# Two-layer graph network: reordered start of the second layer's first block

### Which function is being tuned?

```python
x = x + _L0_ffn_ref(...)                  # ends as two weighted expert rows per row, added to x
xn = _layernorm(x)
# mixer: h = _layernorm(xn, g, b); q, k, v = split(h @ w_qkv)
kv = jnp.sum(_l2norm(k) * v, axis=1)
# graph layers 1 (four heads, width 64) and 2 (one head):
h = (x @ W).reshape(n, heads, -1)
alpha_s = (h * a_src[None]).sum(-1)
alpha_d = (h * a_dst[None]).sum(-1)
```

### What does the change do?

Transfers: SyncE's order becomes first row tile, key weights, W1 and its two vectors, second row tile, value weights, counts, W2 and its two vectors, then the rest. The mixer's gain and shift are issued by ScalarE, on its own queue. W2 and its vectors have semaphores of their own.

First tile: TensorE's order was transposes 0, key 0, features 0, transposes 1, value 0; it becomes transposes 0, key 0, transposes 1, value 0, features 0. The order of the later tiles is as before. ScalarE stores tile 1's transposes before it takes the features of tile 0, and turns the counts into `absent` for tile 0 behind that.

Columns: VectorE makes the four steps of W1 where all eight stood; the four of W2 follow the peaks of tile 4 (the fifth), with `av` as scratch.

```diff
--- before.py
+++ after.py
@@ -1785,8 +1785,8 @@
     heads, width = HEADS1, HID // HEADS1
     got, weighed, raised, combined = ([k.sem(f"front_got{i}") for i in range(2)], *(
         k.sem(f"front_{n}") for n in ("weighed", "raised", "combined")))
-    loaded, affine, vectors, key_weights, value_weights, back, far_made = (
-        k.sem(f"front_{n}") for n in ("loaded", "affine", "vectors", "key_weights", "value_weights", "back", "far"))
+    loaded, loaded2, affine, vectors, vectors2, key_weights, value_weights, back, far_made = (
+        k.sem(f"front_{n}") for n in ("loaded", "loaded2", "affine", "vectors", "vectors2", "key_weights", "value_weights", "back", "far"))
     stats, aggregated, root4, root5, small, normal, turned, stored, dotted = (
         k.sem(f"front_{n}") for n in ("stats", "aggr", "root4", "root5", "small", "normal", "turned", "stored", "dotted"))
     features, kept, one, absents, run = (k.sem(f"front_{n}") for n in ("features", "kept", "one", "absent", "run"))
@@ -1815,20 +1815,17 @@
                     send(sp, YG[:, t % 2, :, :], made[:, t, :, :], got[t % 2])
 
                 fetch(0)
+                sp.dma_start(W[:], third(K_)).then_inc(key_weights, 16)
                 sp.dma_start(W1[:, :, 0:HID], chunks_of(a["L1_gnn_W1"])).then_inc(loaded, 16)
                 for i, v in enumerate(("L1_gnn_a_src1", "L1_gnn_a_dst1")):
                     sp.dma_start(av[:, i, :], a[v].rearrange("h d -> (h d)").rearrange("(a n) -> a n", a=1)
                                  .to_broadcast([128, HID])).then_inc(vectors, 16)
-                sp.dma_start(W[:], third(K_)).then_inc(key_weights, 16)
-                with nc.allow_non_contiguous_dma(reason="one gain or shift per partition"):
-                    for i, v in enumerate(("L1_mix_ln_in_g", "L1_mix_ln_in_b")):
-                        sp.dma_start(gc[:, i, :], a[v].rearrange("(k p) -> p k", p=128)).then_inc(affine, 16)
+                fetch(1)
                 sp.dma_start(V[:], third(V_)).then_inc(value_weights, 16)
-                fetch(1)
                 send(sp, k.CT, k.counts, back)
-                sp.dma_start(W2[:, :, 0:HID], chunks_of(a["L1_gnn_W2"])).then_inc(loaded, 16)
+                sp.dma_start(W2[:, :, 0:HID], chunks_of(a["L1_gnn_W2"])).then_inc(loaded2, 16)
                 for i, v in enumerate(("L1_gnn_a_src2", "L1_gnn_a_dst2")):
-                    sp.dma_start(av2[:, i, :], a[v].to_broadcast([128, HID])).then_inc(vectors, 16)
+                    sp.dma_start(av2[:, i, :], a[v].to_broadcast([128, HID])).then_inc(vectors2, 16)
                 for t in range(2, NT):
                     fetch(t)
                 sp.wait_ge(keys, NT)
@@ -1852,29 +1849,42 @@
                                            weights[:, c, h * HALF:(h + 1) * HALF], start=(c == 0), stop=(c == KD - 1))
                     mm.then_inc(ready, 1)
 
-                turn(0)
-                for t in range(NT):
+                def key(t):
                     pe.wait_ge(stored, t + 1)
                     if t == 0:
                         pe.wait_ge(key_weights, 16)
-                    if t >= 1:
+                    else:
                         pe.wait_ge(copied, t)
                     rows(t, W, 4, keys)
+
+                def value(t):
                     if t == 0:
-                        pe.wait_ge(dotted, 8)
+                        pe.wait_ge(value_weights, 16)
+                    else:
+                        pe.wait_ge(multiplied, t)
+                    rows(t, V, 6, values)
+
+                def feature(t):
+                    if t == 0:
+                        pe.wait_ge(dotted, 4)
                     if t >= 2:
                         pe.wait_ge(kept, t - 1)
                     for c in range(KD):
                         mm = pe.matmul(k.PS[0:PT, 2 + t % 2, 0:HID + 2 * heads], F[:, t % 2, c, :], W1[:, c, :],
                                        start=(c == 0), stop=(c == KD - 1))
                     mm.then_inc(features, 1)
+
+                turn(0)
+                key(0)
+                turn(1)
+                value(0)
+                feature(0)
+                for t in range(1, NT):
+                    key(t)
+                    feature(t)
                     if t + 1 < NT:
                         turn(t + 1)
-                    if t == 0:
-                        pe.wait_ge(value_weights, 16)
-                    if t >= 1:
-                        pe.wait_ge(multiplied, t)
-                    rows(t, V, 6, values)
+                    value(t)
 
             @block.scalar
             def _(act):
@@ -1896,19 +1906,15 @@
                                              ACT.Identity, bias=gc[:, 1, c:c + 1], scale=gc[:, 0, c:c + 1])
                     ins.then_inc(stored, 1)
 
-                act.activation(w1, w1, ACT.Exp).then_inc(raised, 1)
-                roots(0)
-                act.wait_ge(affine, 32)
-                store(0)
-                for t in range(NT):
-                    if t + 1 < NT:
-                        roots(t + 1)
+                def relate(t):
                     if t == 0:
                         act.wait_ge(back, BOTH)
                         act.wait_ge(far_made, 1)
                     if t >= 2:
                         act.wait_ge(run, heads * (t - 1))
                     act.activation(absent[:, t % 2, :], k.CT[:, t, :], ACT.Relu, scale=NEG, bias=far[:]).then_inc(absents, 1)
+
+                def key(t):
                     act.wait_ge(keys, t + 1)
                     if t >= 1:
                         act.wait_ge(multiplied, t)
@@ -1917,6 +1923,8 @@
                     act.wait_ge(squared, t + 1)
                     act.activation(halves(Kn[:]), pair, ACT.Copy).then_inc(copied, 1)
                     act.activation(rn[:, t:t + 1], ss[:, t:t + 1], ACT.Sqrt).then_inc(rooted, 1)
+
+                def take(t):
                     act.wait_ge(features, t + 1)
                     act.wait_ge(root5, t + 1)
                     hidden = k.PS[0:PT, 2 + t % 2, 0:HID + 2 * heads]
@@ -1924,6 +1932,25 @@
                                    ACT.Copy, scale=std5[:, t:t + 1])
                     act.activation(AS8[:, t, :], hidden[:, HID:HID + 2 * heads], ACT.Copy, scale=std5[:, t:t + 1])\
                         .then_inc(kept, 1)
+
+                act.activation(w1, w1, ACT.Exp).then_inc(raised, 1)
+                with nc.allow_non_contiguous_dma(reason="one gain or shift per partition"):
+                    for i, v in enumerate(("L1_mix_ln_in_g", "L1_mix_ln_in_b")):
+                        act.dma_start(gc[:, i, :], a[v].rearrange("(k p) -> p k", p=128)).then_inc(affine, 16)
+                roots(0)
+                act.wait_ge(affine, 32)
+                store(0)
+                roots(1)
+                key(0)
+                store(1)
+                take(0)
+                relate(0)
+                for t in range(1, NT):
+                    if t + 1 < NT:
+                        roots(t + 1)
+                    relate(t)
+                    key(t)
+                    take(t)
                     if t + 1 < NT:
                         store(t + 1)
 
@@ -1988,18 +2015,26 @@
                             dve.scalar_tensor_tensor(out=row, in0=absent[:, t % 2, :], scalar=a_s, in1=row,
                                                      op0=ALU.subtract, op1=ALU.min).then_inc(run, 1)
 
+                over = lambda v, n: v.rearrange("p (o n) -> p o n", o=1).to_broadcast([128, n, HID])
+
                 def columns():
 
-                    dve.wait_ge(loaded, 32)
-                    dve.wait_ge(vectors, 64)
                     wide = prod[:, 0:KD * HID].rearrange("p (c n) -> p c n", c=KD)
-                    slim = prod[:, KD * HID:(KD + 2) * HID].rearrange("p (c n) -> p c n", c=2)
-                    over = lambda v, n: v.rearrange("p (o n) -> p o n", o=1).to_broadcast([128, n, HID])
                     link = Chain(dve, dotted)
+                    dve.wait_ge(loaded, 16)
+                    dve.wait_ge(vectors, 32)
                     for i in range(2):
                         link(dve.tensor_tensor(wide, W1[:, :, 0:HID], over(av[:, i, :], KD), ALU.mult))
                         link(dve.tensor_reduce(W1[:, :, HID + heads * i:HID + heads * (i + 1)],
                                                wide.rearrange("p c (h d) -> p c h d", h=heads), AX.X, ALU.add))
+
+                def columns2():
+
+                    slim = av[:]
+                    link = Chain(dve, dotted, 4)
+                    dve.wait_ge(loaded2, 16)
+                    dve.wait_ge(vectors2, 32)
+                    for i in range(2):
                         link(dve.tensor_tensor(slim, W2[:, :, 0:HID], over(av2[:, i, :], 2), ALU.mult))
                         link(dve.tensor_reduce(W2[:, :, HID + i:HID + i + 1], slim.rearrange("p c (o n) -> p c o n", o=1), AX.X, ALU.add))
 
@@ -2013,13 +2048,17 @@
                 combine(0)
                 normalise(0)
```

(10 more changed lines are left out.)

### Where does the old version spend its time?

One profiled execution on the slowest core, in us unless ns is written; L12 is line 12 of the kernel. 1 busy time (PEld: TensorE's weight loads), 2 busy tenths in 40 slices (PEclk: granted clock), 3 DMA queues, 4 the chain that ended last, 5 costly groups with the idle time before them and its releaser, 6 DMA issues. The chain is left out here.

```text
span 1932.3 us, 19217 instructions
## 1 busy us (share of the span) xinstructions
PE 1668.4 (86%) x6394; PEld 1011.1 (52%) x6395; DVE 971.6 (50%) x1934; ACT 671.2 (35%) x1255; POOL 364.5 (19%) x310
## 2 busy tenths in 40 slices
PE   3969999699899996799994599997989799968698
PEld 2646666366565553466662366653433255735364
DVE  6635555799983224021111576646765544546222
ACT  2445555564332110111111234316765642322111
POOL 0577774000000000344431000000000000000354
PEclk9989999899999997899997799998988898979799
DMA  6210001200303333644436311010000100044654
GB/s 153 49 33 2 2 2 4 66 1 1 80 1 105 106 111 110 198 122 130 121 116 204 80 32 48 1 52 0 1 1 1 49 1 0 1 147 143 186 172 128
DMA packets 89438, 133.44 MB, mean 69 GB/s; under 512 B 49116, under 2 KB 61392, under 8 KB 89108
## 3 DMA queue, kind: packets, MB, share of 16 engines
q1 hardware_dynamic: 54446, 84.74, 15.0%
q0 software_dynamic: 34912, 47.66, 9.5%
HBM read 101.82 MB, written 34.03 MB: 70 GB/s over the span
## 5 line engine op out<-in xcount | busy, mean ns | idle before, releaser
L1572 POOL DMA_INDIRECT moe_ring<-normal_rows,LT x40 | 48.5, 1213 | 985.9 <-DVE LT L1515 938.4
L272 POOL DMA_INDIRECT edge_list<-KEY,EPOS x160 | 196.8, 1230 | 115.9 <-issue 56.8
L1634 PE MATMUL PS<-moe_W,moe_ring 128*125 x480 | 166.6, 498 | 3.0 <-ACT moe_ring L1696 3.0
L1656 PE MATMUL PS<-moe_W,moe_ring 128*125 x480 | 161.7, 487 | 2.1 <-ACT moe_ring L1706 2.1
L339 PE MATMUL PS<-dst_hot,src_hot 125*125 125x500 bf16 (+1 forms) x630 | 124.7, 356 | 20.2 <-DVE dst_hot L467 20.2
L806 PE MATMUL PS<-XN_layer,gcn_block 125*125 125x384 f32 x400 | 134.9, 494 | 0.0
L1634 PEld LDWEIGHTS PS<-moe_W,moe_ring 128*125 128x125 f32 x480 | 89.0, 192 | 60.8 <-issue 8.8
L1754 DVE TENSOR_TENSOR moe_ring<-PS,moe_ring 125x768 f32<-125x768 f32 x40 | 38.3, 958 | 160.7 <-PE PS L1656 160.7
L1656 PEld LDWEIGHTS PS<-moe_W,moe_ring 128*125 128x125 f32 x480 | 87.0, 188 | 57.4 <-issue 2.8
L339 PEld LDWEIGHTS PS<-dst_hot,src_hot 125*125 125x125 bf16 x630 | 84.2, 143 | 61.2 <-DVE dst_hot L467 23.7
L467 DVE TENSOR_SCALAR dst_hot<-iota_nodes,edge_ends 125x1250 bf16<-125x1250 f16 x210 | 114.8, 547 | 0.0
(11 more groups left out here) (365 smaller groups left out, 2898.2 us busy)
## 6 DMA issues: line engine op xcount, KB each, us to landing
moe_W<-in_L_ffn_w_fc SPq DMA_DIRECT2D x8, 1152.0 KB, 7.8
moe_W<-in_L_ffn_w_proj SPq DMA_DIRECT2D x8, 1152.0 KB, 14.3
moe_W<-in_L_ffn_W SPq DMA_DIRECT2D x8, 1152.0 KB, 11.0
normal_rows<-moe_rt_Z SPq DMA_DIRECT2D x20, 336.0 KB
front_YG<-y_rows SPq DMA_DIRECT2D x10, 672.0 KB
mixer_W<-in_L_mix_w_qkv SPq DMA_DIRECT2D x2, 2304.0 KB, 12.3
X<-in_x SPq DMA_DIRECT2D x5, 672.0 KB
gcn_features<-open_HS SPq DMA_DIRECT2D x5, 672.0 KB
```

What stands on the lines that cost most here:

```text
L272: pool.indirect_dma_start(out=k.edge_list, out_offset=bass.IndirectOffsetOnAxis(ap=k.EPOS[:, c:c + 1], axis=0), in_=k.KEY[:, c:c + 1], in_ ...
L1634: mm = pe.matmul(k.PS[0:PT, 2 + j % 2, 0:F0], XT[:, c, :], W1[:, bass.ds(e, 1), c, :].rearrange("p o n -> p (o n)"), start=(c == 0), stop= ...
L1656: mm = pe.matmul(k.PS[0:PT, 5 + h, 0:HALF], GT[:, c, :], W2[:, bass.ds(e, 1), c, h * HALF:(h + 1) * HALF].rearrange("p o n -> p (o n)"), s ...
```

### What were the times without the change?

| | |
|---|---|
| median of 3 runs | 1934.11 us (1930.81 to 1935.25) |
| the profiled execution | 1934.07 us, span 1932.3 us, granted clock 0.932 |
| TensorE busy | 1668.4 us (86%) |
| VectorE / ScalarE / GpSimd busy | 971.6 us (50%) / 671.2 us (35%) / 364.5 us (19%) |
| `front` in the trace | about 1033 to 1275 us |

### Faster or slower?

Run time went down by 1.3%.

The kernel after takes 1908.89 us, median of four runs (1907.69 to 1914.17), against 1934.68 us before in the same comparison: ratio 0.9872, 95% interval 0.9853 to 0.9891, which is 25.8 us less. The profiled execution is the slowest of the four: 1914.17 us, span 1912.4 us, granted clock 0.933.

The account below looks back on a forecast made before the run. TensorE was taken to bound the block once it runs, its start held by VectorE's wait for the second layer's last vector. 24 us gained less 2 given back: 1934.1 - 22 = 1912 us, range 1906 to 1920.

Parts of the forecast that it names:

- its sum: Whole kernel: 24 us gained at the second key product, 2 us given back, 1934.1 - 22 = 1912 us.
- The timings of the sum: Block's start: column steps near 1048 to 1056, tile 1's transposes near 1062, second key product near 1074 or 1075, not 1098.36.
- The give-back: Ahead of tile 2's transposes: counts decide the first peaks and VectorE brings those transposes late, 2 us of the 24 lost.
- The feared case: Block's start: gains' small packets and W1 land some 25 us later, tile 0 starts near 1076, 1938 us; slower 0.02.
- The second layer's columns at the fifth tile: Tile 5: the moved columns cost about 2.8 us of VectorE, which has slack there, and nothing on TensorE.
- The stages behind shift by the gain: Program behind the block: later stages move earlier by the block's gain, in a net 22 us.

### Why was the prediction right, and where one step was not?

Forecast 1912 us, range 1906 to 1920; measured 1908.9. "The block" is the stretch from the issue of the first row tile's load to the end of the last value product. In one profiled execution of each kernel it went from 234.1 to 210.6 us.

**The cause.** Before the change VectorE stood 29.17 us, until 1073.95, for the last vector of the second graph layer, a transfer behind some 10.8 MB in one queue (by the shapes in the code), because one function made the extra columns of both graph layers ahead of the first feature product. TensorE waited 23.06 us for it. The feature products of this block use only the first layer's columns. Moving the second layer's columns to the fifth tile, and nothing else, shortened the block by 18.0 of the 23.5 us and gave 1922.43 us. Putting them back at the start of the kernel after took away all of the gain: 1933.65 us, ratio 1.0003. It was the wait, not the work: with all eight steps left at the start and only their transfers (0.5 MB) issued early, the steps cost TensorE no wait at the features, and the kernel took 1921.3 us. The Trainium skill, "DMA: Bandwidth & Descriptors", section "Queues, rings and completion order", says that each DMA engine takes the descriptors of one ring in their order. The trace agrees: the second layer's vectors, 0.26 MB, issued near 1049 behind the weights and the counts, were there some 24 us later, and issued early, behind 2.1 MB, within 7.1 and 8.7 us.

**The second wait.** The other 5.5 us of the block were a wait that the first had covered. ScalarE made the first tile's mask from the counts (an input of the graph layer's running minimum, the peaks) ahead of taking that tile's key product and features, and so ahead of storing tile 1's transposes, which the second key product needs; with only the columns moved it stood 9.89 us for the counts, and TensorE 6.45 us for ScalarE's store of tile 1. The prediction did not name this wait; its sum came out all the same, because the change removes it too, by the new order on ScalarE. It carries the rest of the gain: the columns moved and the mask made behind the store, with transfers and products left as they were, gave a block of 209.7 us and 1911.7 us in all, against 210.6 and 1908.9 for the whole change. The new order of transfers and the new order of products are then worth nothing that these runs can show. With the columns moved and the mask made late in all four kernels, the block takes 210.6 us with both new orders, 209.7 with neither, 212.1 with the new transfers alone and 214.3 with the new products alone, each in one execution. So with the new product order the transfer order is needed.

**The timings of the sum.** The first layer's column steps were to start near 1048 and end near 1056; they did at 1046.80 and 1053.9. The transposes of tile 1 were put near 1062 and came at 1059.87, as the block also began 1.8 us earlier in this execution. The features were to take 2.83 us, at the full clock. So they did, at a granted clock of 1.00, against 5.36 us at a granted clock of 0.54 behind the old 23 us gap, which is nearly the lower of the two levels. The Trainium skill, "TensorE: Matmul & The Clock Gate", Part 1 (the clock gate), says that the array runs at 2.4 GHz when it has been busy and at 1.2 GHz when it has been idle; the two lengths of the same product agree. The second key product was put near 1074 in place of 1098.36, 24 us earlier; it came at 1070.98, and counted from the block's own start 39.9 us in place of 65.5, a gain of 25.6.

**The give-back: right in size, wrong in its first cause.** I gave 2 us back, because the counts would now decide the first peaks, and VectorE, which has the value step and tile 2's normalisation behind them, would bring tile 2's transposes late. 1.86 us came back, as a gap ahead of those transposes, and they did wait for VectorE. That the size fits is partly luck, as I had no row for it. And the counts did not set the peaks in this kernel: ScalarE had waited 7.54 us for TensorE's feature product, took the features and only then made the mask, at 1071.71, with no wait for the counts. The first peaks (L2012) waited 13.26 us for that mask (L1915; lines of the kernel after):

```profile
1071.18 0.47 ACT L1931 ACTIVATE hx<-PS,front_std 125x256 f32<-125x256 f32 x1 [7.54 <-PE PS L1873]
...
1071.71 1.33 ACT L1915 ACTIVATE front_absent<-CTb,front_far 125x1250 bf16<-125x1250 uint16 x1
1073.08 3.21 DVE L2012 TENSOR_SCALAR RUN<-front_absent,AS 125x1250 f32<-125x1250 bf16 x4 [13.26 <-ACT front_absent L1915]
```

The counts were close behind: with the first features made ahead of tile 1's transposes, ScalarE waited 6.46 us for them until 1071.16, and the gap ahead of tile 2's transposes grew to 3.41 us.

**The gains on their own queue.** The feared case was that the mixer's gain and shift, loaded in 4-byte pieces on ScalarE's queue, would land some 25 us later beside the large transfers. It did not come: issued at 1031.18 and 1031.66 on ScalarE's queue, the two landed within 6.4 and 8.0 us, in place of 12.0 and 11.1 on the shared one, and issuing the second took 0.56 us in place of 4.68. No run here has this part alone.

**The second layer's columns at the fifth tile.** They were to cost VectorE about 2.8 us and TensorE nothing. They took 2.9 us, and TensorE was busy 40.00 of 40 us up to there and 50.00 of the 50 us behind.

**The stages behind shift by the gain.** Nearly. The block gave 23.5 us and the medians differ by 25.8, and in the profiled execution the rest of the program took 5.4 us longer than before. That rest varies from execution to execution: from the end of the block to the end of the span it took 663.1 to 672.5 us over the eight profiles, with the same instructions. Of the 5.4 us, 3.6 are there within 120 us behind the block, in the attention stage: the same VectorE instruction starts 113.7 us behind the block's end before the change and 117.3 us behind it after. Below are windows of 30 us from 50 us behind the block's end (stretch, length, busy of PE, PEld, DVE, ACT and POOL, granted clock, DMA share, GB/s), in the kernel before, in the kernel after, with the columns moved alone, and with the first products in the old order:

```profile
1317.00:1347.00 30.00, 26.98 (x77) 11.52 (x78) 20.52 (x18) 16.68 (x23) 0.00 (x0) 0.93 0.00 1
```

```profile
1291.70:1321.70 30.00, 25.65 (x66) 10.40 (x67) 21.44 (x19) 18.01 (x24) 0.00 (x0) 0.83 0.00 1
```

```profile
1298.20:1328.20 30.00, 26.99 (x66) 11.05 (x67) 20.04 (x18) 16.67 (x23) 0.00 (x0) 0.81 0.00 1
```

```profile
1293.40:1323.40 30.00, 27.71 (x82) 11.63 (x80) 19.69 (x19) 16.79 (x24) 0.00 (x0) 0.97 0.00 1
```

In the same 30 us TensorE issued 77, 66, 66 and 82 matmuls at a granted clock of 0.93, 0.83, 0.81 and 0.97; the rest of those programs took 665.3, 670.7, 672.5 and 663.1 us, so in these four the longer rest goes with the lower granted clock. The 2.3 us between block and medians lie inside this variation, and no run here settles whether the change has a part in them. With the columns moved alone, the time lay about 6 us above what its block gives, and the rest in its profile was 7.2 us longer than before. All four of its executions lay high, 1918.02 to 1922.99 us, so it need not be chance; why the rest is longer in that kernel stays open.

### What carries over to other kernels?

When an engine waits for a load, ask what in that wait the next product needs: a helper that prepares the weights of two layers waits for the later one's. Move what is needed late to where the engine has slack before touching the order of the queue. And when the longest wait goes, look for the next on another engine's program order: here ScalarE's wait for the counts, hidden by the first, was a quarter of the gain.

To judge a change of one block in a long program, measure the block from its first issue to its last product: the rest varied by 9 us between the profiles of these eight kernels, more than most of the parts tried here.

### What did the runs show of the hardware that was not expected?

- Short gaps cost TensorE twice. Behind a gap of 3.41 us the value product took 9.34 us in place of 7.91, and behind one of 6.45 us the key product 9.62 in place of 7.90. Behind one of 2.88 us a value product took 9.60 us. The granted clock over these products was 0.85, 0.83 and 0.82. Behind a gap of 1.86 us nothing was lost: 7.91 us at 1.00.
- The granted clock of one and the same stretch of code (30 us of the attention stage) lay between 0.81 and 0.97 in one execution each of four kernels that differ only ahead of it and run on one core, and the rest of the program was 663.1 to 672.5 us long with it. Within one kernel the time also moved: ten executions with the columns put back lay between 1930.44 and 1937.9 us.
- 0.5 MB moved to the front of the queue (W2, 0.26 MB, and two vectors spread from 1 KB to 0.13 MB each) brought the counts at the queue's end about 6 us later (ScalarE's wait for them ended 45.6 us after the block's start, in place of 39.4 in the kernel with the columns moved alone), far more than 0.5 MB at the 287 GB/s of that stretch, 1.8 us. More than half of it was there early: the key weights, next in the queue, landed 18.3 us after the block's start in place of 14.8. Why was not tried.
